# Patch embedding, norms and image projections as one pipeline of twelve batches

## What was changed

- Each of the twelve windows runs on by itself through all three norms, the position and the projections, as one row batch of 96; the rows stay in `vt` and are no longer written out and read back before the projection. One pass j of the loop on each engine holds the steps of several windows at different depths.
- The class token with its position is row 119 of the atoms' table (tile 0 has 120 rows); its stacks are copied into each image.
- Cutting a window out moves to ScalarE, without normalising: the patch weights are centred over both axes beforehand, and the norm's scale is applied after the product. The second norm's sum of squares is ScalarE's, its scaling VectorE's.
- Stacks of a whole half stay in `pt[h]` and are written in ten transfers when the half is done, with 37 f16 values (222 bytes) in a run where a run held 555 values; the values and rows `vt` are written per window.
- The first four images' loads are issued within the second half of the windows. The first load of the experts' weights is issued after all of these writes have landed.
- Scales of `wo` and of the duplicated q/k weights and the copies of the table into `moving` move from VectorE to ScalarE; the value and router weights are put side by side, so that one product of 200 columns replaces two.

The core of the diff:

```diff
-PER = 3
-TILES = 1 + -(-B // PER)
-HALF_TILES = TILES // 2
+NWIN = 2 * G
+NT0 = NWIN + 1
+PR = B // 2 * G
            ...
-            def images_out(h):
-                sp.wait_ge(img_ready, 2 + h)
-                sp.dma_start(himg[h * IH:(h + 1) * IH, 1:NIMG, :].rearrange("i (n w) d -> i n w d", n=G),
-                             img[h][:]).then_inc(himg_out[h], 16)
-                sp.wait_ge(himg_out[h], 32 - 16 * h)
-                for t in range(1 + HALF_TILES * h - h, HALF_TILES if h == 0 else TILES):
-                    n = tile_rows(t)
-                    sp.dma_start(xp[t - 1][0:n, :], himg[tile_images(t)].rearrange("i r d -> (i r) d"))\
-                        .then_inc(xp_in[h], 16)
+
+            def window_out(i):
+
+                h, w = divmod(i, G)
+                sp.wait_ge(tile_v, i + 2)
+                sp.dma_start(vimg[h * IH:(h + 1) * IH, 1 + w:NIMG:G, :], vt[w][:]).then_inc(win_out[w], 16)
+
+            def parts_out(h):
+
+                for done in (tile_k1, tile_k2, tile_q1, tile_ql, tile_qm):
+                    sp.wait_ge(done, 1 + G * (h + 1))
+                sp.wait_ge(cls_put, h + 1)
+                for i in (slice(0, XS), slice(XS, IH)):
+                    for x in range(5):
+                        sp.dma_start(pimg[h * IH + i.start:h * IH + i.stop, :, x * HG * NIMG:(x + 1) * HG * NIMG]
+                                     .rearrange("i p n -> p i n"),
+                                     pt[h][:, x, i].rearrange("p i g n -> p i (g n)")).then_inc(part_out[h], 16)
            ...
+                if l.c == 0:
+                    sp.wait_ge(part_out[0], 80)
+                    sp.wait_ge(mask_out, 16)
+                    sp.wait_ge(mv_ready, XS)
+                if l.c == XS:
+                    sp.wait_ge(part_out[0], 160)
                 if l.c == HEAD - 1:
-                    for t in range(TILES - PT, TILES):
-                        tiles_out(sp, t)
+                    sp.wait_ge(part_out[1], 160)
            ...
+            for i in range(G):
+                window_out(i)
+            parts_out(0)
            ...
+            for i in range(G, NWIN):
+                window_out(i)
+                if i == G + 1:
+                    for n in range(XS):
+                        load(Turn(n))
            ...
             sp.wait_ge(b2_split, 1)
             sp.dma_start(b2x[1:2, :], b2low[:]).then_inc(b2_low_in, 16)
-            sp.wait_ge(txt_out, 16)
+            for h in range(2):
+                sp.wait_ge(part_out[h], 160)
+            for w in range(G):
+                sp.wait_ge(win_out[w], 32)
            ...
-            sp.wait_ge(late_ready, 2)
+            sp.wait_ge(late_ready, 5)
             load_w1(Turn(0))
            ...
+            def tile_scale(t):
+
+                n = tile_rows(t)
+                less = tab[0:n, E:EN] if t == 0 else vt[(t - 1) % G][:, H * 32 + E:H * 32 + EN]
+                pool.wait_ge(tile_mean, t + 1)
+                pool.tensor_scalar(less, mvp[0:n, t, 0:1], -1.0, None, ALU.mult)
+                pool.tensor_scalar(varp[0:n, t:t + 1], mvp[0:n, t, 1:2], EPS, None, ALU.add).then_inc(tile_rstd, 1)
+                pool.wait_ge(tile_rstd, 4 * t + 1)
+                pool.tensor_tensor(rstdp[0:n, t:t + 1], varp[0:n, t:t + 1], halfs[0:n, 0:1], ALU.pow).then_inc(tile_rstd, 1)
+                pool.wait_ge(tile_rstd, 4 * t + 2)
+                pool.tensor_tensor(stdp[0:n, t:t + 1], varp[0:n, t:t + 1], rstdp[0:n, t:t + 1], ALU.mult).then_inc(tile_rstd, 1)
+                pool.wait_ge(tile_rstd, 4 * t + 3)
+                pool.tensor_scalar(stdp[0:n, t:t + 1], stdp[0:n, t:t + 1], 1.0 / W_SCALE, None, ALU.mult).then_inc(tile_rstd, 1)
+
            ...
+            for j in range(NT0 + 3):
+                if j >= 3:
+                    tile_second(j - 3)
            ...
+                if 0 <= j - 2 < NWIN:
+                    place(j - 2)
+                if j + 1 < NWIN:
+                    patch_deviation(j + 1)
+                if 0 <= j - 1 < NWIN:
+                    y_deviation(j - 1)
+                if 0 <= j - 1 < NT0:
+                    tile_scale(j - 1)
            ...
+            def patch_window(i):
+
+                h, w = divmod(i, G)
+                if w == 0:
+                    act.wait_ge(image_in[h], 16 * C)
+                if i >= 2:
+                    act.wait_ge(pe_patchT, i - 1)
+                act.activation(xni[i % 2][:].rearrange("p c (r q) -> p c r q", q=PATCH),
+                               xi[h][:].rearrange("p c (r w) -> p c r w", r=PATCH)[:, :, :, w * PATCH:(w + 1) * PATCH]
+                               .rearrange("p c (f r) q -> p (c f) r q", f=2), ACT.Copy).then_inc(patch_cut, 1)
            ...
+            def y_squares(i):
+
+                act.wait_ge(patch_y, i + 1)
+                act.activation(square[0:PR, i % 2, :], yi[i % 2][:], ACT.Square, accum_out=sumy[:, i:i + 1])\
+                    .then_inc(y_square, 1)
            ...
+            for j in range(NT0 + 3):
+                if 0 <= j - 3 < NT0:
+                    tile_values(j - 3)
+                if j < NWIN:
+                    patch_turned(j)
+                if 0 <= j - 2 < NT0:
+                    tile_round(j - 2)
+                if j + 1 < NWIN:
+                    patch_window(j + 1)
+                if 0 <= j - 1 < NWIN:
+                    y_squares(j - 1)
            ...
+                if 0 <= j - 2 < NT0:
+                    tile_firsts(j - 2)
            ...
+                    last = dve.tensor_scalar(wlg[:, f2 * C + c, :], wl[:, f2, c, :], g1[:, f2, c:c + 1], None, ALU.mult)
+            last.then_inc(w_step, 1)
+            dve.wait_ge(w_step, 1)
+            dve.tensor_reduce(rowm[:], wlg[:], AX.X, ALU.add).then_inc(w_step, 1)
+            dve.wait_ge(w_step, 2)
+            dve.scalar_tensor_tensor(out=wlg[:], in0=spread(rowm[:].unsqueeze(2), 2, D), scalar=-1.0 / D, in1=wlg[:],
+                                     op0=ALU.mult, op1=ALU.add).then_inc(w_step, 1)
+            dve.wait_ge(small, 3)
            ...
-                dve.tensor_scalar(xni[i % 2][:].rearrange("p c (r q) -> p c r q", q=PATCH),
-                                  xi[h][:].rearrange("p c (r w) -> p c r w", r=PATCH)[:, :, :, w * PATCH:(w + 1) * PATCH]
-                                  .rearrange("p c (f r) q -> p (c f) r q", f=2),
-                                  mvi[:, i, 0:1], rstdi[:, i:i + 1], ALU.subtract, ALU.mult).then_inc(patch_norm, 1)
            ...
+                dve.scalar_tensor_tensor(out=yi[i % 2][:], in0=bank[0][0:PR, 0:D], scalar=rstdi[:, i:i + 1],
+                                         in1=bias_all[0:PR, :], op0=ALU.mult, op1=ALU.add).then_inc(patch_y, 1)
            ...
+            for j in range(NT0 + 3):
+                if 0 <= j - 3 < NT0:
+                    tile_stacks(j - 3)
+                if 0 <= j - 2 < NT0:
+                    tile_normal(j - 2)
+                if 0 <= j - 2 < NWIN:
+                    y_scale(j - 2)
+                if j + 1 < NWIN:
+                    stats_of_patches(j + 1)
+                if 0 <= j - 2 < NT0:
+                    tile_rest(j - 2)
            ...
+                if 0 <= j - 1 < NWIN:
+                    y_out(j - 1)
+                if 0 <= j - 1 < NT0:
+                    tile_moments(j - 1)
            ...
+            for j in range(NT0 + 2):
+                if j < NWIN:
+                    patch_transpose(j)
+                if 0 <= j - 2 < NT0:
+                    tile_transpose(j - 2)
+                if 0 <= j - 1 < NWIN:
+                    patch_embed(j - 1)
+                if 4 <= j < 9:
+                    small_product(j)
+                if 0 <= j - 2 < NT0:
+                    tile_project(j - 2)
+            for done in (tile_k1, tile_q1, tile_ql, tile_qm, tile_v):
+                pe.wait_ge(done, NT0)
+            pe.wait_ge(late_ready, 6)
             pe.wait_ge(banks_ready, 1)
```

More of the change, by code:

```diff
@@ L262, in build @@
         IH = B // 2
[L263 to L281, removed]
+        with ExitStack() as late:
+            b2r = late.enter_context(nc.sbuf_tensor("b2r", [1, E * D], F32))
+            b2low = late.enter_context(nc.sbuf_tensor("b2low", [1, E * D], F16))
+        xi = [sbe(f"xi{i}", [PR, C, PATCH * IMG]) for i in range(2)]
+        wlg = sbe("wlg", [P, 2 * C, D])
+        rowm = sbe("rowm", [P, 2 * C])
         g1 = sbe("g1", [P, 2, C])
@@ L321, in build @@
         txt_neg = sbe("txt_neg", [B, P])
+        txtT = sbe("txtT", [P, B])
+        mask = sbe("mask", [B, NAT], F16)
+        stp = sbe("stp", [P, NT0, 6])
+        mvp = sbe("mvp", [P, NT0, 2])
+        varp = sbe("varp", [P, NT0])
+        rstdp = sbe("rstdp", [P, NT0])
+        stdp = sbe("stdp", [P, NT0])
+        xnp = [sbe(f"xnp{i}", [P, D]) for i in range(2)]
+        xh = [sbe(f"xh{i}", [DK, 2, NAT + 1], F16) for i in range(2)]
+        xl = [sbe(f"xl{i}", [DK, 2, NAT + 1], F16) for i in range(2)]
```

(146 more changed lines are left out.)

746 lines of the change are left out of this document (291 added, 455 removed).

## The computation

```python
x = patches(img)                                # 32, 36, 768
x = layernorm(x, ln1_g, ln1_b) @ W_lin + b_lin
x = layernorm(x, ln2_g, ln2_b)
x = concat([cls_token, x]) + pos_embedding      # 37 rows of an image
t = (cfg[atoms] != 0) @ sub_e + max(cfg[atoms] - 1, 0) @ occ_e
h = concat([x, t])                              # 165 rows
h = h + attention(norm(h), w_qkv, w_out)        # 12 heads; k serves as value too
h = h + routed_ffn(norm(h), Ws, bs, W1, b1, W2, b2)   # 8 experts, gelu
```

## Where the time went without the edit

| | us |
|---|---|
| median of 3 runs | 661.75 |
| lowest, highest | 659.68, 667.0 |
| profiled execution, its own time | 655.1 |
| its span | 653.2 |
| PE / DVE / ACT / POOL busy | 524.5 / 473.3 / 398.7 / 343.1 |
| chain that ended last: PE, POOL, DMA, DVE | 51%, 12%, 10%, 9% |

### Its profile

One profiled execution on the slowest core, in us unless ns is written; L12 is line 12 of the kernel. 1 busy time (PEld: TensorE's weight loads), 2 busy tenths in 40 slices (PEclk: granted clock), 3 DMA queues, 4 the chain that ended last, 5 costly groups with the idle time before them and its releaser, 6 DMA issues.

```text
span 653.2 us, 26548 instructions
## 1 busy us (share of the span) xinstructions
PE 524.5 (80%) x9566; PEld 463.5 (71%) x9567; DVE 473.3 (72%) x1429; ACT 398.7 (61%) x1051; POOL 343.1 (53%) x458
## 2 busy tenths in 40 slices
PE   1678358963799899889998888973299999999994
PEld 1578348852577677677777767752199999999994
DVE  6698426343569899888999878865478778878783
ACT  0041025420578898888988878962087677777772
POOL 9447644220146878777888777887112232232232
PEclk9698859675689999999999999996599999999998
DMA  9500123553324444444445444300312222222220
GB/s 236 114 4 2 51 60 93 158 164 62 69 55 94 101 100 101 101 100 95 104 96 100 87 97 91 99 24 25 104 43 64 71 63 60 67 69 58 59 60 3
DMA packets 102916, 52.30 MB, mean 80 GB/s; under 512 B 65938, under 2 KB 98450, under 8 KB 102821
## 3 DMA queue, kind: packets, MB, share of 16 engines
q1 hardware_dynamic: 92498, 40.77, 27.6%
q0 software_dynamic: 8032, 8.38, 4.2%
q10 hardware_dynamic: 2290, 1.86, 1.2%
HBM read 34.43 MB, written 17.20 MB: 79 GB/s over the span
## 4 chain that ended last, share of the span: by engine, by line
PE 51%; POOL 12%; DMA 10%; DVE 9%; issue 8%; ACT 5%; SPq 4%; ACTq 1%; POOLq 0%; DVEq 0%
PE bank L1835 11%; PE bank L1629 5%; PE bank L1722 5%; DMA vimg<-vt 3%; PE bank L1709 3%; PE bank L1813 3%; PE bank L1712 3%; ACT pa L905 3%; PE bank L1818 3%; DMA txt<-in_x_txt 3%; PE bank L1815 3%; PE bank L1817 3%; PE bank L1814 3%; PE bank L1516 2%; POOL otl L843 2%
## 5 line engine op out<-in xcount | busy, mean ns | idle before, releaser
L854 POOL DMA_INDIRECT out<-res,r x49 | 48.4, 988 | 138.6 <-DVE res L1469 135.3
L905 ACT ACTIVATE pa<-bank,seen_now 119x468 f32<-119x468 f32 x128 | 83.2, 650 | 43.3 <-PE bank L1629 41.4
L1040 ACT ACTIVATE hf<-bank,b1T 128x128 f32<-128x128 f32 x294 | 81.4, 376 | 33.7 <-PE bank L1818 33.7
L1294 DVE TENSOR_REDUCE mxa<-bank 119x3 bf16<-119x468 f32 x128 | 81.4, 636 | 13.7 <-PE bank L1642 13.1
L1629 PE MATMUL bank<-moving,k1T 32*64 32x156 f16 (+1 forms) x768 | 70.4, 237 | 19.1 <-ACT pa L905 9.8
L1462 DVE TENSOR_TENSOR hl<-hf,hh 128x384 f16<-128x384 f32 x98 | 54.6, 559 | 24.5 <-ACT hh L1045 22.8
L1835 PE MATMUL bank<-w_hi,hh 128*128 x294 | 72.3, 246 | 0.0
L1835 PE MATMUL bank<-w_lo,hh 128*128 x294 | 72.3, 246 | 0.0
L1835 PE MATMUL bank<-w_hi,hl 128*128 x294 | 72.3, 246 | 0.0
L1629 PEld LDWEIGHTS bank<-moving,k1T 32*64 32x64 f16 (+1 forms) x768 | 43.2, 105 | 38.6 <-issue 27.6
L1629 PE MATMUL bank<-q,tabm 32*64 32x156 f16 (+1 forms) x768 | 69.0, 232 | 0.0
(11 more groups left out here) (274 smaller groups left out, 2102.5 us busy)
## 6 DMA issues: line engine op xcount, KB each, us to landing
wstage<-in_L_ffn_W SPq DMA_DIRECT2D x32, 192.0 KB, 4.0
r<-routed SPq DMA_DIRECT2D x49, 96.5 KB, 1.9
wstage<-in_L_ffn_W SPq DMA_DIRECT2D x16, 288.0 KB, 4.1
pimg<-pt SPq DMA_DIRECT2D x10, 416.2 KB
xi<-in_x SPq DMA_DIRECT2D x6, 576.0 KB, 12.8
part<-pimg SPq DMA_DIRECT2D x32, 83.2 KB
moving<-pimg SPq DMA_DIRECT2D x32, 83.2 KB
tok<-txtd SPq DMA_DIRECT2D x32, 59.5 KB
```

The lines of the kernel that those rows point to most:

```text
L905: act.activation(pa[a.slot(2)][j][:], bank[4][0:NAT, 0:HG * SK], ACT.Exp, scale=float(D) ** -0.5 / QK_SCALE ** 2, bias=gone).then_inc(exp_ ...
L1040: last = act.activation(hf[s][:, fc, :], bank[2 + 2 * s + c][:, m * P:(m + 1) * P], ACT.Gelu, bias=b1T[:, bass.ds(ex * FC + fc, 1)], scale ...
L1294: dve.tensor_reduce(mxa[f.slot(2)][0:NAT, :, 32 * j + DH], bank[7][0:NAT, 0:HG * SK].rearrange("p (g n) -> p g n", g=HG), AX.X, ALU.max).t ...
```

## Measured

The kernel now needs 5.5% more time.

| | before | after |
|---|---|---|
| median (us) | 660.71 (657.9 to 667.0, 10 runs) | 698.24 (692.96 to 705.47, 10 runs) |
| ratio to before | 1 | 1.0547, 95% interval 1.0498 to 1.0597 |
| profiled execution, its own time | 655.1 | 709.4 |
| its span | 653.2 | 707.5 |
| first normalisation of a batch to last stack | - | 49.2 to 178.0 |

The kernel became 5.5% slower.

The account below looks back on a forecast made before the run. No single limit before attention: passes of about 105 us from near 32 end near 137 us; 20 us of write-out puts expert weights at about 160, 6 or 7 us earlier than 166.6. Forecast 655 us, range 640 to 676.

Parts of the forecast that it names:

- The pass: Stretch before attention: one turn of the pipeline across four engines takes near 7.5 us; twelve and three short ones, about 105 us.
- the patch product: First piece of each pass, before the projections: 1.95 us, taken from the profile of the kernel before.
- the projection: In each pass, 36 weight loads at 121 ns: 4.4 us at the mixed clock, estimated 3 at full clock.
- the two ScalarE copies and the VectorE difference: In each pass, before the next rows can be normalised: copies of about 0.45 us each, difference of the same size.
- all the rest: In each pass, turns between engines: about 1.5 us.
- The second price: TensorE's clock in each pass: projections estimated at 3 us at full clock, against 4.4 us at the mixed clock.
- The write-out: After the passes, the second half's stacks leave in 10,240 packets of 222 bytes: 20 us, with the expert weights waiting behind.
- The price of 31 ns a packet: Write-out of the second half's stacks: time per packet of this queue, worked out from its share over 16 engines.
- The event it measured by: First scaled piece of expert weights, said to wait for the weight load: about 160 us, against 166.6 before.
- The start: Passes before attention start near 32 us, since weights are centred first.
- Attention and experts keep their times: After the stretch before attention: attention and experts take as long as before the change.
- The other side: Passes take 9 us as engines wait for each other in program order: 679 us; slower by over 1% given 0.26.

## Afterwards

### Why the prediction was wrong

It forecast 655 us with a range of 640 to 676; 698 us were measured. What it removed and where it looked was right: the reload of the rows from DRAM vanished, one serial pipeline took its place, and the expert weights wait behind the write-out of the second half's stacks. Two terms of its sum were too small, the time of one turn of the pipeline's loop (a pass, which brings every batch one step on) and the time of that write-out, and the two costs behind them, spaced writes and small packets, are the main cause of the 37.5 us that the change lost. With both taken out, the kernel runs at 0.9893 of the time before: an image's rows ordered by window, so that stacks are written as runs of six neighbours, and the second half's stacks not written out (its images attend with those of the first half). With the first alone it runs at 1.0326, with the second alone at 1.0256, and the change as it is at 1.0547. Leaving the write-out away removes all of it, also the 20 us that were forecast, so these ratios show where the loss lies; how far each term was off is read from the traces. In the changed kernel's profile the last stack came at 178 us instead of the forecast 137, the first scaled piece of expert weights 33.5 us behind it instead of 23, and attention took 9.5 us longer than before.

**The pass was put at 7.5 us and takes 9.2 to 10.0.** It is 10.0 in the changed kernel's profile, and 9.2 and 9.3 in two kernels with the same spaced writes, one without the second write-out and one with larger packets. This step failed by its prices; its terms also add up to 7.8, not 7.5. In one pass of the changed kernel, from 151.4 to 161.7 us, the patch product took 3.8 us where 1.95 was put, the projection 2.3 where 3 was put, the two ScalarE copies and the VectorE difference behind it 3.0 where 1.35 was put, and all the rest 1.1 where 1.5 was put. The copies and the difference were priced at 0.45 us by a row of the kernel before, where 333 f16 values were written next to each other. In the change a batch is one column of patches, and its values go to every sixth place of the image's rows; such a write of 288 values takes 1.16 us, 1.38 us and 1.15 us in the three operations that stand on the chain (they overlap a little there), where a dense copy takes 0.41. Written as runs of six, the three take 0.48, 0.64 and 0.46 us, and the pass 6.6 us. The Trainium skill, SBUF — State Buffer, in the section Door 1: The DMA port swizzle, says that the memory has lines of 16 bytes, and that at least two accesses to a line in a row are needed for the full rate. By that, steps of 12 bytes should be slow, and the trace agrees: 1.16 against 0.48 us. The figure given there of steps of up to eight bf16 values for free does not hold for these writes, six f16 values apart. That the lines are the reason, no run here shows.

The second price was TensorE's: the sum took the full clock. While the batches pass it was granted 0.68 on average in the changed kernel's profile, and 0.77 and 0.79 in the two other kernels with spaced writes. The patch product took 3.84 us at the lower of its two levels (1.2 GHz) against 1.95 at the higher (2.4 GHz), since TensorE stood idle in each pass while the spaced copies ran: it waited 39.7 us for the normalised rows in thirteen batches, and 26.3 us with the runs of six, where the granted clock between 60 and 100 us was 1.00. With 24 more matmuls a pass instead, whose results nobody reads, the clock rose to 0.93 and the passes fell to 8.3 us, yet the kernel stayed at 1.0530: the clock follows from the waits here, and the time it gave back was lost at the write-outs.

**The write-out was put at 20 us and takes 29.5 to 36.** The count of packets (10,240 of 222 bytes) was right; a packet holds 111 f16 values, three groups of 37, and not the 37 that the section on the change names. The price of 31 ns a packet was the mean over all traffic of a queue, 441 bytes a packet; these writes to DRAM took 46 ns (29.5 us x 16 engines / 10,240) in the changed kernel's profile and 56 ns (35.8 us) in two other kernels. Faster passes do not explain the longer ones: with the second write-out left out and the passes at 9.2 us, the first took 37 us as well. Why the changed kernel's profile shows less stays open. With runs of 1,110 bytes the same data left in 10.7 us, 84 ns a packet: 13 bytes a nanosecond and engine against 4 to 5. The Trainium skill, DMA: Bandwidth & Descriptors, Specifications, names 512 bytes as the least transfer for the full rate, with a read-modify-write below it; the trace agrees on the rate, and shows nothing of the mechanism.

Only a part of the write-out is exposed. From the last stack to the first scaled piece of weights are 33.5 us in the changed kernel, 18.5 us with the second write-out left out and 18.6 us with packets of 1,110 bytes: attention's own start takes that long, and a write-out of 10.7 us is hidden beside it. So the small packets cost about 15 us there.

**The event it measured by was read too simply.** The prediction said that the first scaled piece of weights waits for the weight load. In the kernel before that load was issued at 144.2 us, and ScalarE scaled the piece at 166.5 us, behind attention's first exponentials (chain of waits, start and duration):

```profile
144.24 0.54 SPq L632
...
162.97 0.65 ACT pa L905
```

In the changed kernel two things opened together at 207.7 to 207.8 us: the weight load, which waits until the write-out has landed, and attention's first exponential, which had waited 18.7 us for the 3 KB of experts' bias in the same queue (33.9 us with the runs of six alone). Which of the two holds the stage no run here separates; both leave the queue behind the small packets.

**That the sum saw only one write-out was a third weakness.** There are two, one for each half, and each keeps the DMA engines full for 30 to 38 us. When six passes take less than the first write-out and the issues queued behind it, the second has to wait: with the runs of six the last stack was made at 134.7 us, 43 us earlier, and the second write-out was issued at 150.5. So they brought only 2.2%, about 15 us. Undoing both gives 0.065 of the time before, the two alone 0.022 and 0.029; the difference of 0.014 is hardly more than the intervals of the four ratios allow, and it is the trace that shows the queueing.

**The start was later by a little.** The sum let the passes start near 32 us, three of them short ones; the first statistics came at 36.3 us (15.7 in the kernel before), and the first batch was normalised at 49.2.

**"Attention and experts keep their times" held for the experts only.** From the first expert activation to the end are 178.7 us before and 178.6 after. From the first piece of weights to the first expert activation were 308.0 us before, and 317.5 to 320.6 us in all the runs that kept the loads of attention. The granted clock while the images attend is 0.96 in both kernels, so it is not the clock. By the diff, the change touches that stretch only by where tiles lie and in which order rows were written. The loss stands in few places: behind the first image the kernel before has none that takes over 9.5 us, and the changed one has four of 10.1 to 11.6. Part of these 10 us may be the kernel before's own scatter, since its profiled execution was 5.6 us below its median. The rest stays open.

**The other side had been named**, at 679 us, with passes of 9 us. By the sum itself, twelve passes longer by 1.5 us make 673. The passes came near that, but the reason given, engines waiting for each other in program order, is not what made them long: with the same program order and runs of six they take 6.6 us.

### What to carry to other kernels

Price an operation by a row with the same step between its elements, not by one with the same number of them: a change of tiling that alters which values come together decides between spaced writes, small packets, or both. Price a transfer by rows of the same direction and size of packet, never by the mean of a queue. And where a stage has two limits one behind the other, undo both before judging either: here the runs of six alone and the second write-out left out alone gave back 2 to 3% of the time, and the two together more than 6%.

### What the runs showed that was not expected

Idle TensorE time was paid twice here: as the wait itself, and in the clock. Writing the stacks in runs of six took 0.7 us off each of three ScalarE and VectorE operations, 2.1 us in all, and shortened the pass by at least 2.6 us (to 6.6, from 9.2 or more), since the patch product's matmuls fell as well, to 351 ns from 433 or more.

Two more DMA issues an image, at about 0.65 us each on SyncE's queue, cost attention 21 us (317.5 to 338.7), when its loads were cut to fit the larger packets. SyncE's queue moved the same 39.86 MB over the kernel, and between 220 and 420 us the DMA engines' busy share was 0.44 with and without them, while SyncE's waits for other engines fell from 33 to 5.6 us: the issuing queue had become the limit.

A 3 KB transfer stopped ScalarE for 19 us here, and for 34 with the runs of six. ScalarE waits for a part of the experts' bias before attention's first exponential, though only the experts read it, and in the change that transfer stands in SyncE's queue behind the write-out.
